# Start of a fused metaformer kernel: the first unit's normalisation divided among engines, and products of constants on TensorE

## The chip, the cores and the metric

The kernel runs on one core of one Trainium2 chip. The engines are PE (TensorE, matrix products and transposes into PSUM), DVE (VectorE), ACT (ScalarE), POOL (GpSimd) and SP (SyncE, which here only starts transfers). The metric is device time in microseconds. Times of a trace count from the start of its span.

## What is computed

Input x is (4, 128 channels, 128, 128), f32. The reference, cut to what matters:

```python
def _block(x, ...):                     # t: tokens x channels
    t = _ln(t, ln0_g, ln0_b)
    y1 = _ln(t, ln1_g, ln1_b)
    t = t + (sigmoid(y1) * y1) @ W_out.T
    y2 = _ln(t, ln2_g, ln2_b)
    wht = y2 @ W_whiten.T
    k = square(relu(wht @ W_key.T))
    r = sigmoid(wht @ W_recep.T)
    return t + r * (k @ W_value.T)

x = x + _block(_ln_c(x)) + _block(_ln_c(x) transposed in height and width)
t = tokens of x
t = t + experts(_ln_t(t))   # 64 experts, each takes its 8 best tokens of an image
```

A token's result in `_block` doesn't depend on its place, so both calls give the same and one is computed, its result doubled.

## The kernel before

The tokens are cut into 64 units of 1024 tokens (`UNITS`), eight groups of 128. A unit passes through stages that are skewed over the steps: in `step(i)` each engine works for unit i (keys and values), i+1 (called e: third normalisation and y2), i+2 (f: second normalisation turned, silu, att), i+3 (a: first normalisation's g0 and b0, second statistics), i+4 (d: first statistics and scaling), and for i-1 and i-2 on the way out. `run_steps` runs steps -4 to 65; most are in two hardware loops. Each engine's order of work is written out by hand, and the engines meet at semaphores only. The first four steps, in which few units are in flight, take the first 50 us.

The stages of the start, with the lines that the prediction follows:

- Statistics on DVE (L645). POOL makes var, rstd and, for the second normalisation, a shift from them (L358 to L365, small operations of 128x8).
- z0 = (x - mean) * rstd on DVE (L739, eight instructions). POOL multiplies by g0 (L383) and adds b0 (L386): t0.
- z1 = t0 * rstd + shift on ACT (L486, eight instructions: groups 0 to 3 at the end of one step, 4 to 7 in the next). PE turns z1 (L924 of z1_tok), ACT makes y1 (L518) and tanh (L524), DVE silu (L660), PE the product with W_out (L1012, "att"), DVE adds it to t0 (L731) and takes statistics.
- z2 = t1 * rstd on DVE (L651), turned by PE (L924 of work), split by ACT (y2_hi, L509) and DVE (y2_lo, L686) into two parts of less precision, and multiplied by the split key weights (L934).

Ahead of its steps PE folds the weights (L1018 to L1028), and ACT copies the folded weights out (L566 to L578). DVE makes the low half of the split weights (L749, `split_weights`) after step -3. PE waits for it before it starts any step:

```python
            pe.wait_ge(fold_ready, 8)
            pe.wait_ge(fold_lo, 1)
            run_steps(pe, step)
```

After the units come the picked tokens' experts (from about 1300 us).

Of the kernel before, what the change touches and what calls it, by code (L numbers as in the profile page):

```python
# [9 lines left out]
ALU = mybir.AluOpType  # L10
# [4 lines left out]
P = 128  # L15
BATCH, TOKENS = 4, 128 * 128
HALF = 512
# [33 lines left out]
LN_STEPS = {0: 2, 1: 4, 2: 2, 3: 2}  # L51

UNROLL = 4
LAST = (UNITS - 1, None)
PICK_PARTS = {0: ((0, TOPK),), 1: ((0, TOPK - 2), (TOPK - 2, TOPK))}
FOUND = ((0, 2), (2, TOPK))
Z1_FIRST = 4
# [6 lines left out]
def metaformer_kernel(nc, x, cst, wff, outs):  # L64
    ctx = ExitStack()
    with ctx:
# [3 lines left out]
        def sem(name):  # L70
            return ctx.enter_context(nc.semaphore(name))
# [136 lines left out]
        recep_done, recep_ready = sem("recep_done"), sem("recep_ready")  # L208
        key_done, relu_done, value_done = sem("key_done"), sem("relu_done"), sem("value_done")
        sq_done = sem("sq_done")  # L210
        rk_ready, rk_turned, x1_ready = sem("rk_ready"), sem("rk_turned"), sem("x1_ready")
        z3_parked = sem("z3_parked")
        z3_turned, tn_turned = sem("z3_turned"), sem("tn_turned")
# [15 lines left out]
        def at(u, d):  # L229
            return (u[0] + d, u[1])  # L230
# [4 lines left out]
        def real(u):  # L235
            return u[1] is not None or 0 <= u[0] < UNITS

        def wait(eng, s, u, per=1, k=None):

            v = per * u[0] + (per if k is None else k)  # L240
            if u[1] is not None:
                eng.wait_ge(s, u[1] * (UNROLL * per) + v)
            elif v > 0:
                eng.wait_ge(s, v)
# [123 lines left out]
        def _(pool):  # L368
# [7 lines left out]

            def step(i):
                d, a, f, e, b, c = at(i, 4), at(i, 3), at(i, 2), at(i, 1), at(i, -1), at(i, -2)
                if real(a):

                    wait(pool, z_ready[0], a)
                    wait(pool, t1_ready, at(a, -2), 2)
                    nc.gpsimd.tensor_tensor(out=z0, in0=z0, in1=gb0[:, 0:1, :].to_broadcast([P, GROUPS, P]),  # L383
                                            op=ALU.mult).then_inc(t0_steps, 1)
                    wait(pool, t0_steps, a, 2, 1)
                    nc.gpsimd.tensor_tensor(out=t0[:, a[0] % 2, :, :], in0=z0,  # L386
                                            in1=gb0[:, 1:2, :].to_broadcast([P, GROUPS, P]),
                                            op=ALU.add).then_inc(t0_steps, 1)
                if real(b):
                    ln(3, b)  # L390
                if real(a):
                    ln(1, a)
                if real(e):

                    wait(pool, t1_ready, e, 2)
                    wait(pool, x1_ready, at(e, -2), 2)
                    nc.gpsimd.tensor_tensor(out=res[:, e[0] % 2, :, :], in0=t1[:, e[0] % 2, :, :], in1=xt[:, e[0] % 4, :, :],  # L397
                                            op=ALU.add).then_inc(res_ready, 1)
                if real(d):
                    ln(0, d)  # L400
                if real(f):
                    ln(2, f)
                if i == (UNITS - 1, None):

                    gather(0)
                if real(c):

                    wait(pool, index_ready, c)
                    v = num(c) * TOPK
                    nc.gpsimd.tensor_copy(cval[:, bass.ds(v, TOPK)], mx[:, c[0] % 2, :]).then_inc(cand_kept, 1)  # L410
                    nc.gpsimd.tensor_copy(cidx[:, bass.ds(v, TOPK)], mi[:, c[0] % 2, :]).then_inc(cand_kept, 1)
# [60 lines left out]
        def _(act):  # L472
# [11 lines left out]
            def scale_z1(u, groups):  # L484
                for g in groups:
                    last = nc.scalar.activation(z1[:, g, :], t0[:, u[0] % 2, g, :], ACT.Identity,  # L486
                                                bias=shift1[:, g:g + 1], scale=rstd[1][:, g:g + 1])
                if g == GROUPS - 1:
                    last.then_inc(z_ready[1], 1)

            def step(i):
# [61 lines left out]
                if real(a):  # L553

                    wait(act, z1_turned, at(a, -1))
                    wait(act, ln_steps[1], a, LN_STEPS[1])
                    scale_z1(a, range(Z1_FIRST))


            act.wait_ge(cst_loaded, 16)  # L560
# [72 lines left out]
        def _(dve):  # L633
# [28 lines left out]
            def step(i):  # L662
# [17 lines left out]
                if real(e):  # L680

                    wait(dve, recep_done, at(e, -2), 2)
                    for h in range(2):
                        wait(dve, y2_ready, e, 2, h + 1)
                        w = slice(h * HALF, (h + 1) * HALF)
                        tt(y2_lo[:, e[0] % 2, w], ms[:, w], y2_hi[:, e[0] % 2, w].bitcast(F32),  # L686
                           ALU.subtract).then_inc(y2_lo_ready, 1)
                if real(d):
                    wait(dve, z_ready[0], at(d, -1))
                    wait_dma(dve, x_loaded[d[0] % 4], d, 4)  # L690
                    stats(0, xt[:, d[0] % 4, :, :])
                if real(a):
                    wait(dve, t0_steps, a, 2)
                    stats(1, t0[:, a[0] % 2, :, :])
                if real(b):
                    scale_rows(3, z3, x1[:, b[0] % 2, :, :], b)
                if real(f) and real(e):
# [36 lines left out]
                if real(d):  # L734

                    wait(dve, ln_steps[0], d, LN_STEPS[0])
                    wait(dve, t0_steps, a, 2)
                    for g in range(GROUPS):
                        last = ts(z0[:, g, :], xt[:, d[0] % 4, g, :], st[0][:, g, 1:2],  # L739
                                  rstd[0][:, g:g + 1], ALU.subtract, ALU.mult)  # L740
                    last.then_inc(z_ready[0], 1)


            dve.wait_ge(pool_const, 8)
# [157 lines left out]
        def _(pe):  # L902
# [40 lines left out]
            def value(i, ch, halves=(0, 1)):  # L943
# [7 lines left out]
                if halves[-1] == 1:  # L951
                    last.then_inc(value_done, 1)

            def step(i):


                f, e, b, c = at(i, 2), at(i, 1), at(i, -1), at(i, -2)
                if real(i):
                    key(i, 1)
                if real(i):  # L960
# [15 lines left out]
                    value(i, 2, (0,))  # L976
                if real(f):
                    wait(pe, z_ready[1], f)

                    turn_all(lambda g: z1[:, g, :], z1_turned, (y2_lo_ready, e))  # L980
                if real(i):
# [21 lines left out]
                if real(e):  # L1003
                    wait(pe, y2_ready, e, 2)
                    key(e, 0)
                if real(f):
                    wait(pe, silu_ready, f)

                    for h in (1, 0):
                        wait_first(h, (recep_ready, i), (y1_ready, f))  # L1010
                        for g in range(h * GROUPS // 2, (h + 1) * GROUPS // 2):
                            last = mm(ms[:, g * P:(g + 1) * P], sl[:, g * P:(g + 1) * P], col("w_out"),  # L1012
                                      start=True, stop=True)
                        last.then_inc(att_done, 1)
# [11 lines left out]
            mm(kps[1][:, 0:HID], centre[:, :], hid[:, 1, 0:HID], start=True, stop=True)  # L1026
            mm(kps[1][:, HID:HID + P], centre[:, :], hid[:, 1, HID:HID + P], start=True, stop=True)
            mm(kv[:, 0:EXPERTS], centre[:, :], col("gate_w"), start=True, stop=True).then_inc(fold_mm2, 1)  # L1028
            pe.wait_ge(fold_ready, 8)
            pe.wait_ge(fold_lo, 1)  # L1030
            run_steps(pe, step)


            pe.wait_ge(rowb_ready, 1)
# [120 lines left out]
```

## Time and profile before

| | us |
|---|---|
| median of 3 runs | 1421.91 |
| runs | 1425.05, 1421.91, 1419.47 |
| profiled execution | 1418.8 |
| its span | 1417.0 |
| PE busy | 1325.0 (94%) |
| DVE busy | 1255.2 (89%) |
| POOL busy | 1181.8 (83%) |
| ACT busy | 1147.8 (81%) |

The span is cut into 40 slices of 35 us on the page; in the first, PE is busy for 3 tenths and POOL for 6, and from the third to the 36th PE's digit is 9. The chain of work that ended last has 89% on PE. So the start is a stretch of its own: all engines depend on each other there, with one to three units in flight, and PE is idle more than half of it.

### The profile page before, as it was taken

To read this page: it belongs to the slowest core of one execution; us is meant where nothing else is said; L and a number is where in the kernel's file an instruction comes from. 1 tells how busy PE (TensorE), PEld (TensorE's weight loads), DVE (VectorE), ACT (ScalarE), POOL (GpSimd) and SP (SyncE) were. 2 spreads that over 40 slices of the span, in tenths; PEclk is the share of its full clock that TensorE was granted. 3 is DMA by queue.
4 is the path that set the end of the run, shared out by engine and by line. 5 is a ranking of instruction groups with operands and counts; after the bars stand their busy time and mean duration, and the time that the engine had idled before them with its cause. 6 is when DMAs were issued, how large, how long until landed. Compare 5 with 4: busy or idle time off the path is not lost.

```text
span 1417.0 us, 22646 instructions
## 1 busy us (share of the span) xinstructions
PE 1325.0 (94%) x6224; PEld 870.9 (61%) x6224; DVE 1255.2 (89%) x2726; ACT 1147.8 (81%) x1668; POOL 1181.8 (83%) x1015
## 2 busy tenths in 40 slices
PE   3899999999999999999999999999999999996592
PEld 2566766666666666666666666676666666662231
DVE  4699999999999999999999999999999999886762
ACT  3789888899888899888998888988889988874240
POOL 6899999999999999999999999999999999834204
PEclk9999999999999999999999999999999999997697
DMA  2163333233322333332333223333323332325690
GB/s 89 44 238 120 119 102 103 93 118 118 118 89 96 111 118 118 102 102 92 118 120 119 89 95 112 118 118 102 98 96 118 118 116 92 101 79 194 261 418 33
DMA packets 69609, 170.39 MB, mean 120 GB/s; under 512 B 8128, under 2 KB 40384, under 8 KB 65344
## 3 DMA queue, kind: packets, MB, share of 16 engines
q1 hardware_dynamic: 68544, 167.81, 34.4%
q0 software_dynamic: 1024, 2.10, 0.5%
q8 instruction: 18, 0.29, 0.1%
q14 instruction: 23, 0.19, 0.0%
HBM read 102.24 MB, written 67.63 MB: 120 GB/s over the span
## 4 chain that ended last, share of the span: by engine, by line
PE 89%; DVE 3%; DMA 2%; POOL 2%; issue 2%; ACT 1%; SPq 0%; POOLq 0%; DVEq 0%; ACTq 0%
PE kv L949 31%; PE key L934 25%; PE misc L924 12%; PE misc L1012 8%; PE misc L934 6%; PE misc L993 5%; DMA expert_weights<-wff_dram 2%; POOL rstd L362 1%; PE misc L1076 1%; PE kv L1052 1%; DVE stats L645 1%; POOL out_dram L465 1%; DVE work L739 0%; DMA x_tok<-out_dram,rows 0%; DVE work L651 0%
## 5 line engine op out<-in xcount | busy, mean ns | idle before, releaser
L949 PE MATMUL kv<-hidden,constants 128*128 128x512 f32 x1024 | 497.9, 599 | 2.1 <-ACT hidden L482 2.1
L362 POOL TENSOR_TENSOR rstd<-var,minus_half 128x8 f32<-128x8 f32 x256 | 423.5, 1654 | 15.0
L477 ACT ACTIVATE hidden<-key,bias_key_recep 128x1024 f32<-128x1024 f32 x256 | 282.8, 1105 | 49.7 <-PE key L934 49.7
L949 PEld LDWEIGHTS kv<-hidden,constants 128*128 128x128 f32 x1024 | 180.9, 189 | 166.1 <-issue 113.8
L482 ACT ACTIVATE hidden<-hidden 128x1024 f32<-128x1024 f32 x256 | 271.3, 1060 | 8.1
L358 POOL TENSOR_TENSOR var<-stats,eps_of_sums 128x8 f32<-128x8 f32 x256 | 171.4, 670 | 104.4 <-DVE stats L645 98.5
L934 PE MATMUL key<-y_chan_hi,w_key_recep_hi 128*128 128x512 f32 x512 | 217.9, 426 | 0.0
L486 ACT ACTIVATE z_tok<-t_tok,shift,rstd 128x128 f32<-128x128 f32 x512 | 208.9, 479 | 7.5 <-POOL shift L365 7.5
L383 POOL TENSOR_TENSOR work<-work,g_b_twice 128x1024 f32<-128x1024 f32 x64 | 204.5, 3195 | 6.5 <-DVE work L739 5.2
L934 PE MATMUL key<-y_chan_lo,w_key_recep_hi 128*128 128x512 f32 x512 | 201.6, 394 | 0.0
L934 PE MATMUL key<-y_chan_hi,w_key_recep_lo 128*128 128x512 f32 x512 | 200.9, 392 | 0.0
L645 DVE BATCH_NORM_STATS2 stats<-x_tok 128x6 f32<-128x256 f32 x512 | 183.0, 420 | 2.1 <-DMA x_tok<-x_dram 2.1
L645 DVE BATCH_NORM_STATS2 stats<-t_tok 128x6 f32<-128x256 f32 x512 | 181.7, 419 | 3.5 <-POOL t_tok L386 3.5
L924 PEld LDWEIGHTS misc<-ident,work 128*128 128x128 f32 x1032 | 121.9, 142 | 81.1 <-issue 64.0
L386 POOL TENSOR_TENSOR t_tok<-work,g_b_twice 128x1024 f32<-128x1024 f32 x64 | 153.7, 2401 | 5.0
L397 POOL TENSOR_TENSOR residual_tok<-t_tok,x_tok 128x1024 f32<-128x1024 f32 x64 | 152.3, 2380 | 0.0
L924 PE MATMUL misc<-ident,work 128*128 128x128 f32 x1032 | 136.3, 276 | 11.4 <-DVE work L651 8.0
L739 DVE TENSOR_SCALAR work<-x_tok,stats,rstd 128x128 f32<-128x128 f32 x512 | 138.8, 345 | 8.4 <-POOL rstd L362 8.2
L542 ACT ACTIVATE work<-misc,bias_key_recep 128x512 f32<-128x512 f32 x128 | 87.2, 689 | 66.1 <-PE misc L934 65.9
L686 DVE TENSOR_TENSOR y_chan_lo<-misc,y_chan_hi 128x512 fp32r<-128x512 f32 x128 | 82.5, 686 | 59.4 <-ACT y_chan_hi L509 59.2
L1012 PEld LDWEIGHTS misc<-constants,work 128*128 128x128 f32 x1024 | 125.6, 194 | 10.8 <-DVE work L660 5.9
L1012 PE MATMUL misc<-constants,work 128*128 128x128 f32 x1024 | 126.4, 277 | 4.8 <-DVE work L660 4.8
(160 smaller groups left out, 2044.6 us busy)
## 6 DMA issues: line engine op xcount, KB each, us to landing
x_tok<-x_dram SPq DMA_DIRECT2D x64, 512.0 KB, 3.9
out_dram<-x_tok SPq DMA_DIRECT2D x64, 512.0 KB, 3.4
z_parked_rows<-z_blocks SPq DMA_DIRECT2D x252, 128.0 KB, 3.5
work<-z_parked_rows SPq DMA_DIRECT2D x63, 512.0 KB, 3.4
expert_weights<-wff_dram SPq DMA_DIRECT2D x16, 1024.0 KB, 11.3
work<-wff_dram SPq DMA_DIRECT2D x8, 1024.0 KB, 16.7
hidden<-wff_dram SPq DMA_DIRECT2D x4, 1024.0 KB, 11.4
x_tok<-wff_dram SPq DMA_DIRECT2D x4, 1024.0 KB, 11.0
```

What stands on the lines that cost most here:

```text
L358: tt(out=var, in0=stat[:, :, 2], in1=eps_sum[:, n, 0:width], op=ALU.add).then_inc(s, 1)
L362: tt(out=rs, in0=var, in1=g_half[:, 0:width], op=ALU.pow).then_inc(s, 1)
L383: nc.gpsimd.tensor_tensor(out=z0, in0=z0, in1=gb0[:, 0:1, :].to_broadcast([P, GROUPS, P]), op=ALU.mult).then_inc(t0_steps, 1)
L386: nc.gpsimd.tensor_tensor(out=t0[:, a[0] % 2, :, :], in0=z0, in1=gb0[:, 1:2, :].to_broadcast([P, GROUPS, P]), op=ALU.add).then_inc(t0_step ...
L477: nc.scalar.activation(hid[:, ch, :], kps[ch % 2][:, :], ACT.Relu, bias=bias_kr[:, ch:ch + 1]).then_inc(relu_done, 1)
L482: nc.scalar.activation(hid[:, ch, :], hid[:, ch, :], ACT.Square).then_inc(sq_done, 1)
L486: last = nc.scalar.activation(z1[:, g, :], t0[:, u[0] % 2, g, :], ACT.Identity, bias=shift1[:, g:g + 1], scale=rstd[1][:, g:g + 1])
L645: last = nc.vector.bn_stats(st[n][:, g:g + 2, :].rearrange("p a s -> p (a s)"), pair(src, g))
L924: last = turn(ms[:, g * P:(g + 1) * P], src(g), ident[:, :])
L934: last = mm(dst[:, h * HALF:(h + 1) * HALF], wt[:, w:w + P], y[:, i[0] % 2, h * HALF:(h + 1) * HALF], start=(n == 0), stop=(n == 2))
L949: last = mm(kv[:, h * HALF:(h + 1) * HALF], col("w_value")[:, ch * P:(ch + 1) * P], hid[:, ch, h * HALF:(h + 1) * HALF], start=(ch == 0), ...
L1012: last = mm(ms[:, g * P:(g + 1) * P], sl[:, g * P:(g + 1) * P], col("w_out"), start=True, stop=True)
```

## The change

Four things, all at the start; the loops are untouched.

- DVE multiplies unit 0's z0 by g0 and adds b0 (`d == FIRST`, at the end of step -4). POOL skips both for unit 0. In step -3 DVE takes the second statistics of unit 0 before the first ones of unit 1; before, it was the other way round.
- DVE scales z1's groups 0 to 3 of unit 0, as soon as POOL's shift is there. ACT scales groups 4 to 7 only. PE's turn waits for both (`z1_first`).
- PE waits for the folded and split weights after step -2 instead of ahead of all steps.
- `keep_warm(n)` multiplies constants (the identity and W_value, 128x512 f32) into a half of the kv tile that nobody reads: two ahead of unit 0's first turn, four between that turn and att, six ahead of unit 0's second turn.

```diff
+                if d == FIRST:
+                    dve.wait_ge(fold_ready, 2)
+                    dve.wait_ge(z_ready[0], 1)
+                    tt(z0, z0, gb0[:, 0:1, :].to_broadcast([P, GROUPS, P]), ALU.mult).then_inc(t0_steps, 1)
+                    dve.wait_ge(t0_steps, 1)
+                    tt(t0[:, 0, :, :], z0, gb0[:, 1:2, :].to_broadcast([P, GROUPS, P]), ALU.add).then_inc(t0_steps, 1)
...
+                if a == FIRST:
+
+                    dve.wait_ge(ln_steps[1], LN_STEPS[1])
+                    for g in range(Z1_FIRST):
+                        last = ts(z1[:, g, :], t0[:, 0, g, :], rstd[1][:, g:g + 1], shift1[:, g:g + 1], ALU.mult, ALU.add)
+                    last.then_inc(z1_first, 1)
...
+            def keep_warm(n):
+
+                for _ in range(n):
+                    mm(kv[:, HALF:UNIT], ident[:, :], col("w_value"), start=True, stop=True)
...
+                if f == FIRST:
+                    keep_warm(2)
+                if e == FIRST:
+                    keep_warm(6)
...
                     wait(pe, z_ready[1], f)
+                    if f == FIRST:
+                        pe.wait_ge(z1_first, 1)
...
+                if f == FIRST:
+                    keep_warm(4)
...
-            pe.wait_ge(fold_ready, 8)
-            pe.wait_ge(fold_lo, 1)
-            run_steps(pe, step)
+
+            def folded():
+                pe.wait_ge(fold_ready, 8)
+                pe.wait_ge(fold_lo, 1)
+
+            run_steps(pe, step, {-2: folded})
```

DVE at the start, before (stats0 and rstd0 belong to the first normalisation, stats1 and rstd1 to the second; work is z0 here):

```order
L645 BN_STATS stats0<-x_tok 128x6 x4
L739 TENSOR_SCALAR work<-x_tok,stats0,rstd0 128x128 x8
L645 BN_STATS stats0<-x_tok 128x6 x4
L645 BN_STATS stats1<-t0_tok 128x6 x4
L739 TENSOR_SCALAR work<-x_tok,stats0,rstd0 128x128 x8
L749 TENSOR_TENSOR w_key_recep_lo<-w_key_recep,w_key_recep_hi 128x640
L660 SCALAR_TENSOR_TENSOR work<-work 128x1024
```

And DVE in the same place now (lines have moved by some numbers):

```order
L647 BN_STATS stats0<-x_tok 128x6 x4
L750 TENSOR_SCALAR work<-x_tok,stats0,rstd0 128x128 x8
L756 TENSOR_TENSOR work<-work,g0_b0_twice 128x1024
L758 TENSOR_TENSOR t0_tok<-work,g0_b0_twice 128x1024
L647 BN_STATS stats1<-t0_tok 128x6 x4
L647 BN_STATS stats0<-x_tok 128x6 x4
L704 TENSOR_SCALAR z1_tok<-t0_tok,rstd1,shift1 128x128 x4
L750 TENSOR_SCALAR work<-x_tok,stats0,rstd0 128x128 x8
L766 TENSOR_TENSOR w_key_recep_lo<-w_key_recep,w_key_recep_hi 128x640
L662 SCALAR_TENSOR_TENSOR work<-work 128x1024
```

DVE has three groups more: the two passes, and four scalings that stand ahead of the scaling of unit 1.

PE from the end of the folding to the first key products, before:

```order
L1028 MATMUL kv<-constants,centre 128x64
L924 MATMUL misc<-ident,z1_tok 128x128 x8
L1012 MATMUL misc<-constants,work 128x128 x8
L924 MATMUL misc<-ident,work 128x128 x8
L924 MATMUL misc<-ident,z1_tok 128x128 x8
L934 MATMUL key0<-y2_chan_hi,w_key_recep_hi 128x512
```

PE in the same place now:

```order
L1058 MATMUL kv<-constants,centre 128x64
L974 MATMUL kv<-constants,ident 128x512 x2
L941 MATMUL misc<-ident,z1_tok 128x128 x8
L974 MATMUL kv<-constants,ident 128x512 x4
L1042 MATMUL misc<-constants,work 128x128 x8
L974 MATMUL kv<-constants,ident 128x512 x6
L941 MATMUL misc<-ident,work 128x128 x8
L941 MATMUL misc<-ident,z1_tok 128x128 x8
L951 MATMUL key0<-y2_chan_hi,w_key_recep_hi 128x512
```

The twelve products stand in three places, each ahead of work that waits for another engine.

## Rows read from the trace of the kernel before

**Rows 1.** Waits of PE, 50 to 1300 us: waiter, releaser, total, times, longest.
```profile
PE misc L924 <- DVE x_tok L676: 1.3, 1, 1.3
```

**Rows 2.** Timeline of PE, 0 to 75 us: start, us, instruction, idle before.
```profile
15.60 0.53 PE L1028 MATMUL kv<-constants,centre 128*128 128x64 f32 x2
23.39 1.94 PE L924 MATMUL misc<-ident,z_tok 128*128 128x128 f32 x8 [7.27 <-DVE w_key_recep_lo L749]
29.06 3.78 PE L1012 MATMUL misc<-constants,work 128*128 128x128 f32 x16 [3.73 <-DVE work L660]
39.24 1.97 PE L924 MATMUL misc<-ident,work 128*128 128x128 f32 x8 [6.39 <-DVE work L651]
42.71 1.94 PE L924 MATMUL misc<-ident,z_tok 128*128 128x128 f32 x8 [1.50 <-DVE y_chan_lo L686]
...
48.29 2.05 PE L1012 MATMUL misc<-constants,work 128*128 128x128 f32 x16 [1.08 <-DVE work L660]
```

**Rows 3.** The same view: the first product, two products and a turn later.
```profile
7.13 2.08 PE L1018 MATMUL key<-constants 128*128 128x512 f32 x2 [7.13 <-DMA constants<-cst_dram]
...
51.55 1.88 PE L949 MATMUL kv<-hidden,constants 128*128 128x512 f32 x4
...
59.50 1.04 PE L924 MATMUL misc<-ident,z_tok 128*128 128x128 f32 x8
```

**Rows 4.** Timeline of POOL, 0 to 50 us.
```profile
12.37 2.34 POOL L386 TENSOR_TENSOR t_tok<-work,g_b_twice 128x1024 f32<-128x1024 f32 x1
16.25 0.20 POOL L358 TENSOR_TENSOR var<-stats,eps_of_sums 128x8 f32<-128x8 f32 x1 [1.54 <-DVE stats L645]
...
18.30 0.20 POOL L365 TENSOR_TENSOR shift<-neg_mean,rstd 128x8 f32<-128x8 f32 x1
...
18.75 1.64 POOL L362 TENSOR_TENSOR rstd<-var,minus_half 128x8 f32<-128x8 f32 x1
22.64 2.86 POOL L383 TENSOR_TENSOR work<-work,g_b_twice 128x1024 f32<-128x1024 f32 x1 [2.26 <-DVE work L739]
25.58 2.34 POOL L386 TENSOR_TENSOR t_tok<-work,g_b_twice 128x1024 f32<-128x1024 f32 x1
31.75 0.20 POOL L358 TENSOR_TENSOR var<-stats,eps_of_sums 128x8 f32<-128x8 f32 x1 [3.82 <-DVE stats L645]
...
36.11 1.81 POOL L362 TENSOR_TENSOR rstd<-var,minus_half 128x8 f32<-128x8 f32 x1
```

**Rows 5.** Timeline of DVE, 0 to 50 us.
```profile
7.66 2.14 DVE L739 TENSOR_SCALAR work<-x_tok,stats,rstd 128x128 f32<-128x128 f32 x8 [2.08 <-POOL rstd L362]
...
20.42 2.14 DVE L739 TENSOR_SCALAR work<-x_tok,stats,rstd 128x128 f32<-128x128 f32 x8 [4.25 <-POOL rstd L362]
...
27.69 1.31 DVE L660 SCALAR_TENSOR_TENSOR work<-work 128x1024 f32<-128x1024 f32 x1 [4.40 <-ACT work L524]
...
30.26 1.40 DVE L645 BATCH_NORM_STATS2 stats<-t_tok 128x6 f32<-128x256 f32 x4
...
37.96 1.23 DVE L651 TENSOR_TENSOR work<-t_tok,rstd 128x1024 f32<-128x1024 f32 x1
```

**Rows 6.** Timeline of ACT, 0 to 50 us.
```profile
17.34 0.23 ACT L578 ACTIVATE w_gate_centred<-kv 128x64 f32<-128x64 f32 x1
18.61 3.19 ACT L486 ACTIVATE z_tok<-t_tok,shift,rstd 128x128 f32<-128x128 f32 x8 [1.03 <-POOL shift L365]
```

**Rows 7.** Timelines of DVE, then of POOL, 46 to 110 us.
```profile
71.92 3.40 DVE L651 TENSOR_TENSOR work<-t_tok,rstd 128x1024 f32<-128x1024 f32 x1
...
71.85 2.38 POOL L383 TENSOR_TENSOR work<-work,g_b_twice 128x1024 f32<-128x1024 f32 x1
74.31 3.22 POOL L386 TENSOR_TENSOR t_tok<-work,g_b_twice 128x1024 f32<-128x1024 f32 x1
```

**Rows 8.** A stretch (each engine's busy time, PEclk, DMA share, GB/s); PE's timeline there.
```profile
1290.00:1295.00 5.00, 2.27 (x12) 1.38 (x10) 2.95 (x9) 2.03 (x4) 3.78 (x5) 0.85 0.79 216
...
1292.90 1.46 PE L924 MATMUL misc<-ident,work 128*128 128x128 f32 x8 [2.10 <-DVE work L722]
```

More of the change, by code:

```diff
@@ L53 @@
 UNROLL = 4
-LAST = (UNITS - 1, None)
+FIRST, LAST = (0, None), (UNITS - 1, None)
 PICK_PARTS = {0: ((0, TOPK),), 1: ((0, TOPK - 2), (TOPK - 2, TOPK))}
@@ L210, in metaformer_kernel @@
         sq_done = sem("sq_done")
+        z1_first = sem("z1_first")
         rk_ready, rk_turned, x1_ready = sem("rk_ready"), sem("rk_turned"), sem("x1_ready")
@@ L378, in step @@
                 d, a, f, e, b, c = at(i, 4), at(i, 3), at(i, 2), at(i, 1), at(i, -1), at(i, -2)
-                if real(a):
+                if real(a) and a != FIRST:
                     wait(pool, z_ready[0], a)
@@ L556, in step @@
                     wait(act, ln_steps[1], a, LN_STEPS[1])
-                    scale_z1(a, range(Z1_FIRST))
+                    if a != FIRST:
+                        scale_z1(a, range(Z1_FIRST))
             act.wait_ge(cst_loaded, 16)
@@ L687, in step @@
                            ALU.subtract).then_inc(y2_lo_ready, 1)
+                if a == FIRST:
+                    wait(dve, t0_steps, a, 2)
+                    stats(1, t0[:, a[0] % 2, :, :])
                 if real(d):
@@ L691, in step @@
                     stats(0, xt[:, d[0] % 4, :, :])
-                if real(a):
+                if real(a) and a != FIRST:
                     wait(dve, t0_steps, a, 2)
                     stats(1, t0[:, a[0] % 2, :, :])
+                if a == FIRST:
+                    dve.wait_ge(ln_steps[1], LN_STEPS[1])
+                    for g in range(Z1_FIRST):
+                        last = ts(z1[:, g, :], t0[:, 0, g, :], rstd[1][:, g:g + 1], shift1[:, g:g + 1], ALU.mult, ALU.add)
+                    last.then_inc(z1_first, 1)
                 if real(b):
```

## The prediction

> **What bounds the kernel now.** I read the page's engine shares first, then who waits for whom on PE, then the timeline of the first 50 us engine by engine. From 50 us on PE hardly waits: its transposes waited once for 1.3 us before the last units [rows 1]. Whatever gets PE into that stretch earlier should come off the end one for one, and nothing inside the loop changes. The first 50 us are different. PE waits there four times: 7.27 us for the low half of the split weights, 3.73 us for the silu of unit 0, 6.39 us for the third scaling of unit 0, then 1.50 us [rows 2]. So the question is by how much the row at 39.24, the transposes of unit 0 for the key products, moves; what follows it hangs on it through y2, the turn of unit 1 and its silu.
>
> In the same rows a turn of eight blocks takes 1.94 us and sixteen att records take 3.78 us; in the steady part the same turn takes 1.04 us, and a 512-column f32 product 0.86 us (two in 1.88) against 2.08 us for the very first one [rows 2, 3]. PE runs at the lower of its two levels (1.2 GHz) at first and at the upper (2.4 GHz) later; the column PEclk prints 1.00 throughout the start, so it is the durations that tell.
>
> **The change, part by part.** All times are those of the profiled execution.
>
> 1. Unit 0's g0 and b0 passes. POOL's second pass ends at 12.37 + 2.34 = 14.71 us [rows 4]. DVE ends its scaling of unit 0 at 7.66 + 2.14 = 9.80 [rows 5]. No row shows DVE doing such a pass; the nearest is a 128x1024 operation of two SBUF operands, 1.23 us [rows 5]. Bounds: 1.2 us, or POOL's 2.34 us if broadcasting were dear. I take 1.23, same engine and size. POOL is idle then. So t0 of unit 0 is there at about 12.3; its statistics (1.43, as in the row of 30.26) end at 13.8, and POOL starts the variance at 13.9 instead of 16.25 [rows 4]: **2.35 us earlier**. Unit 1's statistics, now behind those of unit 0, end at 15.2, before POOL asks for them. POOL's shift is ready at 18.5 - 2.35 = 16.15; unit 1's rstd at 18.05; DVE scales unit 1 from 18.1 to 20.2 instead of from 20.42 [rows 5]; POOL's first pass of unit 1 starts at 20.3 instead of 22.64 [rows 4].
>
> 2. Half of z1 by DVE. Eight scalings take ACT 3.19 us, 0.40 each; ACT's last folding ends at 17.57 [rows 6], so its four end at 19.2. DVE's four (0.27 each by its own scalings) run from 16.2 to 17.3, in time in which it would wait for POOL anyway. ACT is now last, held by folding and no longer by POOL; without DVE's half it would end at 20.8.
>
> 3. The late wait and two products. PE no longer waits for the low weights. Its folding ends at 16.13 [rows 2]; two products follow. At the low level they take 3.4 to 3.8 us and end at 19.5 to 19.9, less if the clock rises among them. PE has then been busy since 13.3 without a gap. In the row at 48.29 the att of unit 1 took 2.05 us after 4.5 us of work and a gap of 1.08 [rows 2], so I take it as risen by the turn. The turn starts at about 19.4 instead of 23.39 and takes 1.04 instead of 1.94: it ends at 20.4 to 20.6, not 25.33, **4.8 us earlier**.
>
> 4. Silu of unit 0. From the turn's end to DVE's start it is 27.69 - 25.33 = 2.36 us (two ACT passes), so it is ready at 22.8 to 23.0. There it meets POOL's passes of unit 1. At 71.92 DVE's operation on two SBUF operands, issued 0.07 us after a POOL pass, took 3.40 us, and ended 1.1 us after that pass; the next POOL pass then took 3.22 instead of 2.4, ending 2.2 us after DVE's [rows 7]. They take turns, whole operations each. POOL's first pass (2.86) ends at 23.16; silu runs until 24.25; POOL's second pass, otherwise done at 25.6, ends at 26.45 instead of 27.92. Only 1.5 us of the gain are left there.
>
> 5. Att of unit 0 and four products. The products end at 20.5 + 4 x 0.86 = 24.0, just ahead of silu: they cost nothing at the upper level. Att runs 24.3 to 26.3. It isn't the last thing waited for: DVE goes through unit 2's statistics to 25.6, then waits for POOL's pass of unit 1. Those statistics end at 27.9 instead of 31.66, and POOL, which handled them at 31.75, does so at 28.0: **3.75 us earlier**. DVE's two t1 additions and third statistics end at 30.7, before POOL reaches them at 32.1.
>
> 6. POOL's row of small operations from there to the third rstd is unchanged (31.75 to 36.11 + 1.81 = 37.92, that is 6.17 us): it ends at 34.2. DVE's third scaling follows as before, and PE's turn starts at 35.5 instead of 39.24.
>
> 7. Six products. They end at 26.3 + 6 x 0.86 = 31.5, 4.0 us before that turn. They fill time but don't reach it. A gap of 2.10 us and a turn behind it were enough in the tail for the granted clock to fall to half during 1290 to 1295 (mean 0.85) [rows 8]. So I expect the clock to be down again around 35.5, and the turns of unit 0 and 1 at 1.94 as now; on average some 0.3 us are kept.
>
> The Trainium skill, "TensorE: Matmul & The Clock Gate", section "Why this matters for your kernels", warns that an idle gap between bursts takes PE back to the low rate. That speaks against the six products here, and by it the sum stays at 3.75.
>
> Sum: 3.75 + 0.3 = about 4.0 us. Everything after 39.24 moves as a block; x loads and expert weights are released by the same work and move with it. The profiled execution took 1418.8 us (span 1417.0 and 1.8 around it), so 1414.8 on its scale. The median of the three runs is 3.1 us above it; on that scale I give **1417.9 us**.
>
> **Rivals.**
> - *A cold turn.* If PE isn't at the upper level at 19.5, the turn ends at 21.5 and silu is ready at 23.8, after POOL's second pass began at 23.24. Silu then waits for it (25.6), ends at 26.7, unit 1's statistics at 29.3: the gain is 2.35 us, 1419.6. For it: no row shows the clock rise that early. Against it: six unbroken microseconds of products.
>
> The Trainium skill, same page, "Part 4: PE-mode transpose", says that the full clock doesn't engage for transposes, by which the turn would be 1.94 us even after the two products. The 1.04 us turn speaks against that as a general rule [rows 3].
> - *The clock holds, or the engines don't take turns.* Without the blocking of step 4 POOL's pass ends at 25.6 and PE's turn moves by 4.6. If the clock also outlives the gap, both turns take 0.9 us less; the second is cut to 0.4, since unit 2's statistics keep DVE until just before silu: 5.9 us, 1416.0. Against it: rows 7 and 8.
> - *The 1.3 us wait vanishes too.* It comes from the collision at 71.9, where POOL came first by 0.07 us [rows 1, 7]. Both sides start from the same statistics, so I expect it to repeat. If not, 5.3 to 7.2 us: 1414.7 to 1416.6.
> - *Slower: the products stand in the way.* If PE stays low all the time, the turn ends at 21.6, four products at 28.4, att at 32.2, and six products (1.71 each) at 42.5, after which the turn may start: 3.3 us later than 39.24, 1425.2 us. It is slower from the point at which six products take over 7 us, so all of them low. Against it: by 24 us PE will have been busy for 10 us.
> - *It doesn't do what it says:* the order on the engines shows that it does; only whether the products hold the clock is open, which is in the cases above.
>
> **How the numbers follow.** The forecast case 0.50, cold turn 0.17, clock holds or no blocking 0.20, the vanished wait 0.08, slower 0.05. A measurement here can tell about 0.5%, 7.1 us, from no change; three runs lie 5.6 us apart. Every case but the far end of one lies within 7.1 us of 1421.9. With the scatter of two medians: faster 0.12, same 0.85, slower 0.03. The range is from 5.9 us of gain and 3.5 of scatter, 1412.5, to 2.35 of gain and 3 of scatter, 1422.5; the slower rival is left out.
>
> **What would show it.** Unit 0's variance on POOL at 13.9; first turn on PE at 19.4, lasting 1.0; silu on DVE lengthened past 23.16, and POOL's second pass of unit 1 lengthened to over 3 us, ending near 26.4; PE's turn for the keys at 35.5, with about 4 us idle before it and 1.9 us long. Wrong would be: a first turn of 1.9 us; no idle time before the row at 35.5 (products too long); PE's rows shifted by other than 4 us at 50 us; or a shift at 50 us that is not found at the end.

## The result and the profile after

| | before | changed |
|---|---|---|
| median, us (5 runs each) | 1421.46 | 1414.06 |
| lowest to highest | 1417.39 to 1425.05 | 1412.85 to 1416.55 |
| profiled execution | 1418.8 | 1414.06 |
| its span | 1417.0 | 1412.3 |

The ratio is 0.9963, 95% interval 0.9948 to 0.9978: 0.37% or 5.3 us faster, clear of no change. The two medians are 7.4 apart, the spans 4.7. Timed again with the other kernels of the last set, the changed kernel gave 1413.14 (8 runs) against 1418.64 (13 runs), 0.9967 (0.9950 to 0.9984).

The changed kernel's timeline of PE, the same stretch as [rows 2] (start, us, instruction, idle before it and what ended that):

```profile
16.29 3.57 PE L974 MATMUL kv<-constants,ident 128*128 128x512 f32 x4
19.69 1.08 PE L941 MATMUL misc<-ident,z_tok 128*128 128x128 f32 x8
20.61 3.60 PE L974 MATMUL kv<-constants,ident 128*128 128x512 f32 x8
24.46 2.05 PE L1042 MATMUL misc<-constants,work 128*128 128x128 f32 x16 [0.25 <-DVE work L662]
26.35 5.32 PE L974 MATMUL kv<-constants,ident 128*128 128x512 f32 x12
35.63 1.09 PE L941 MATMUL misc<-ident,work 128*128 128x128 f32 x8 [3.97 <-DVE work L653]
38.23 1.94 PE L941 MATMUL misc<-ident,z_tok 128*128 128x128 f32 x8 [1.50 <-DVE y_chan_lo L688]
...
43.82 2.05 PE L1042 MATMUL misc<-constants,work 128*128 128x128 f32 x16 [1.08 <-DVE work L662]
45.62 0.47 PE L951 MATMUL key<-y_chan_hi,w_key_recep_hi 128*128 128x512 f32 x1
```

(Each of these f32 products leaves two records, so x12 are six products.) The first turn starts at 19.69 instead of 23.39 and takes 1.08; unit 0's second turn starts at 35.63 instead of 39.24. Six products (5.32 us) lie in the gap before it and 3.97 us stay empty. The last row is the first key product of the first loop step. Before, it stood at 50.10:

```profile
50.10 0.47 PE L934 MATMUL key<-y_chan_hi,w_key_recep_hi 128*128 128x512 f32 x1
```

So the start is 4.48 us shorter. From that product to the last unit's transposes PE needs 1242.91 us (1242.80 before), and from there to the end of the span it is 123.8 us (124.1 before): the shift of the start is found at the end.

What POOL and DVE did, to lay beside [rows 4] and [rows 5]. First the timeline of POOL:

```profile
14.08 0.20 POOL L359 TENSOR_TENSOR var<-stats,eps_of_sums 128x8 f32<-128x8 f32 x1 [6.38 <-ACT bias_key_recep L573]
...
20.45 2.87 POOL L384 TENSOR_TENSOR work<-work,g_b_twice 128x1024 f32<-128x1024 f32 x1 [2.26 <-DVE work L750]
23.40 3.21 POOL L387 TENSOR_TENSOR t_tok<-work,g_b_twice 128x1024 f32<-128x1024 f32 x1
28.15 0.20 POOL L359 TENSOR_TENSOR var<-stats,eps_of_sums 128x8 f32<-128x8 f32 x1 [1.53 <-DVE stats L647]
```

And of DVE:

```profile
9.98 1.23 DVE L756 TENSOR_TENSOR work<-work,g_b_twice 128x1024 f32<-128x1024 f32 x1
11.24 1.23 DVE L758 TENSOR_TENSOR t_tok<-work,g_b_twice 128x1024 f32<-128x1024 f32 x1
...
23.14 1.27 DVE L662 SCALAR_TENSOR_TENSOR work<-work 128x1024 f32<-128x1024 f32 x1 [2.03 <-ACT work L525]
...
26.65 1.42 DVE L647 BATCH_NORM_STATS2 stats<-t_tok 128x6 f32<-128x256 f32 x4 [0.91 <-POOL t_tok L387]
```

DVE's passes took 1.23 us each. Silu fell between POOL's two passes of unit 1, and the second was drawn out to 3.21 us, so unit 1's statistics waited 0.91 us for it.

The granted clock, by stretches of the changed kernel (stretch, each engine's busy time, PEclk, DMA share, GB/s):

```profile
33.00:36.00 3.00, 0.36 (x3) 0.37 (x4) 2.58 (x7) 0.67 (x2) 2.70 (x2) 1.00 0.00 0
36.00:39.00 3.00, 1.50 (x11) 1.29 (x10) 1.60 (x4) 1.09 (x2) 2.92 (x2) 0.60 0.00 0
...
42.00:45.00 3.00, 1.92 (x12) 1.20 (x12) 1.22 (x1) 2.70 (x4) 2.92 (x4) 0.76 0.03 5
```

The clock did fall behind the empty 4 us, but only after unit 0's turn (1.09 us) and before unit 1's (1.94). It reads 0.50 from 39 to 42 us. Further on nothing has changed: PE's wait of 1.3 us in the second loop step is there again.

```profile
71.58 1.16 PE L941 MATMUL misc<-ident,work 128*128 128x128 f32 x8 [1.31 <-DVE x_tok L678]
```

(L678 is what DVE does right behind its third scaling, which took 3.38 us here.)

### The profile page after: what moved, and what is told of

Its sections match the earlier page's. It is cut to its first block, busy times and chain, and to the rows that moved or that the text cites. A ratio compares the mean times of both kernels' runs of the same rounds, so it can differ in the third digit from the quotient of the medians.

```text
span 1412.3 us, 22696 instructions
## 1 busy us (share of the span) xinstructions
PE 1333.9 (94%) x6248; PEld 873.2 (62%) x6248; DVE 1258.1 (89%) x2732; ACT 1146.3 (81%) x1664; POOL 1178.2 (83%) x1013
## 4 chain that ended last, share of the span: by engine, by line
PE 89%; POOL 3%; DVE 3%; DMA 2%; issue 2%; ACT 1%; SPq 0%; POOLq 0%; DVEq 0%; ACTq 0%
PE kv L966 31%; PE key L951 24%; PE misc L941 12%; PE misc L1042 8%; PE misc L951 6%; PE misc L1021 5%; DMA expert_weights<-wff_dram 2%; PE kv L1085 1%; POOL x_tok L445 1%; POOL out_dram L466 1%; PE misc L1109 1%; POOL rstd L363 1%; DVE t_tok L795 0%; DMA constants<-cst_dram 0%; PE key L1099 0%
```

## The experiments

The theory: three things set the start. POOL's two passes of unit 1 and DVE's operations on two SBUF operands take turns by whole operations; the g0 and b0 passes give 2.3 us; and the products act through the clock alone. The rivals: that DVE and POOL share, that the products and the late wait carry the change, or that the products stand in PE's way. Two starts that differ by 0.3 us or less are taken as equal. What follows is read from single profiled executions, except where a table gives medians; the times of all of them stand in a table at the end of this section.

**Without the six products.**

```diff
-                if e == FIRST:
-                    keep_warm(6)
```

> The changed kernel without the six products ahead of unit 0's second turn. If they only fill idle time and the clock falls behind them anyway: that turn still starts at 35.6 us (35.63 in the changed kernel), but takes 1.9 instead of 1.1 us, so everything from unit 1's first turn on (38.23) is 0.85 us later, and the key products of the first loop step start at 46.5 instead of 45.6. Rival (six products matter as time, PE was held by them): the turn starts earlier than 35.6. Rival (they matter for more than one turn): the start of the key products moves by over 1.5 us.

Its timeline of PE:

```profile
35.83 1.94 PE L941 MATMUL misc<-ident,work 128*128 128x128 f32 x8 [9.32 <-DVE work L653]
39.28 1.94 PE L941 MATMUL misc<-ident,z_tok 128*128 128x128 f32 x8 [1.50 <-DVE y_chan_lo L688]
44.87 3.76 PE L1040 MATMUL misc<-constants,work 128*128 128x128 f32 x16 [1.09 <-DVE work L662]
48.30 0.55 PE L951 MATMUL key<-y_chan_hi,w_key_recep_hi 128*128 128x512 f32 x1
```

The turn is where it was, and takes 1.94: the products neither hold it nor bring it forward. But the third row was in nobody's sum. Unit 1's att ran on the low clock (3.76 instead of 2.05), and the key products of the first loop step start at 48.3, 2.7 later than with the six products. One unit further on DVE met POOL, as in [rows 7]: with att late, DVE's second addition to t1 started at 48.66 instead of 45.91 and POOL's last variance at 50.78 instead of 48.21, so that POOL came to its g0 pass together with DVE's third scaling. DVE, then POOL:

```profile
52.90 3.37 DVE L653 TENSOR_TENSOR work<-t_tok,rstd 128x1024 f32<-128x1024 f32 x1
...
52.83 2.36 POOL L384 TENSOR_TENSOR work<-work,g_b_twice 128x1024 f32<-128x1024 f32 x1
```

PE waited 1.5 us more for it. The one profiled execution took 1418.43 us, against 1414.06 of the changed kernel and 1419.33 of the kernel before beside it. The rows of the start show 4.2 us of the difference (2.7 and 1.5). That the whole differs by about as much is in part chance: at the last unit's transposes this execution is 5.6 us later, and its tail is 1.4 us shorter. Of the two rivals to a worth of 0.85 us the second holds: the start moves by over 1.5 us, in this execution.

**Without the two products.**

```diff
-                if f == FIRST:
-                    keep_warm(2)
```

> The changed kernel without the two products ahead of unit 0's first turn. Theory (cold turn, and DVE and POOL take turns): PE waits from 16.5 to 19.7, the turn takes 1.9 instead of 1.1 us, silu is ready at 24.0 instead of 23.1, after POOL's second pass of unit 1 began at 23.4, so DVE's silu lasts until 26.8 and unit 0's second turn starts at 37.0 instead of 35.6. Rival (DVE and POOL share): silu takes 1.2 us, the second turn starts at 35.6 or up to 0.9 later.

DVE's silu and POOL's passes in its timelines, then PE:

```profile
23.53 3.06 DVE L662 SCALAR_TENSOR_TENSOR work<-work 128x1024 f32<-128x1024 f32 x1 [2.65 <-ACT work L525]
...
23.16 2.34 POOL L387 TENSOR_TENSOR t_tok<-work,g_b_twice 128x1024 f32<-128x1024 f32 x1
...
36.81 1.97 PE L941 MATMUL misc<-ident,work 128*128 128x128 f32 x8 [2.96 <-DVE work L653]
```

As the theory had it. The first turn started at 19.20 and was cold (1.97), silu came 0.37 us after POOL's second pass had begun, took 3.06 us, and ended 1.1 us after that pass. The second turn starts at 36.8. This is the "cold turn" of the rivals, made on purpose. Here too unit 1's att ran on the low clock (3.79), and DVE's third scaling was caught behind POOL's pass in the first loop step (3.37, PE waits 1.50). With ten of the twelve products left, this execution took 1420.84 us, more than the kernel before beside it (1419.33).

**POOL does unit 0's passes again.**

```diff
-                if d == FIRST:
...
-                    tt(z0, z0, gb0[:, 0:1, :].to_broadcast([P, GROUPS, P]), ALU.mult).then_inc(t0_steps, 1)
-                    dve.wait_ge(t0_steps, 1)
-                    tt(t0[:, 0, :, :], z0, gb0[:, 1:2, :].to_broadcast([P, GROUPS, P]), ALU.add).then_inc(t0_steps, 1)
```

> The changed kernel with unit 0's g0 and b0 passes back on POOL, and the old order of DVE's statistics. By the sum the passes are worth 2.35 us at POOL's variance (16.4 instead of 14.1). PE's two products then end well ahead of the first turn (22.0 instead of 19.7), a gap of 2 us. If the blocking between DVE and POOL eats the same in both, unit 0's second turn starts at 38.0 instead of 35.6. If it starts at 36.6 or earlier, the passes are worth less than half of what the sum gave them.

Measured: POOL's variance at 16.19 us, the second turn at 37.76, 2.13 later than in the changed kernel. The first turn starts only 0.6 later, at 20.25: I had expected 22.0, but ACT's four scalings, not the statistics, are what PE waits for, and they moved less. That reached nobody, because silu (at 23.71, 2.81 long) was caught by POOL's first pass, which ended at 25.44, and ran 1.1 us past that end; POOL sets the pace here.

**DVE's passes alone, in the kernel before.** The same lines added to it, and POOL's skipped; no products, ACT scales all of z1, and PE waits for the split weights first.

> The kernel before with unit 0's g0 and b0 passes on DVE and nothing else of the change: no products, ACT scales all of z1, PE waits for the split weights first. Theory: POOL's variance at 14.1 instead of 16.25, PE's first turn at 21.3 instead of 23.4 and cold (1.94 us), silu after POOL's second pass, unit 0's second turn at 36.9 to 37.0 instead of 39.24: a gain of 2.3 us, over half of the whole. Rival (the products and the late wait carry the change): a gain under 1 us.

```profile
21.06 1.94 PE L934 MATMUL misc<-ident,z_tok 128*128 128x128 f32 x8 [4.99 <-DVE w_key_recep_lo L759]
...
36.90 1.97 PE L934 MATMUL misc<-ident,work 128*128 128x128 f32 x8 [6.69 <-DVE work L652]
```

The second turn starts 2.34 us earlier than before, and the key products of the first loop step too (47.76 instead of 50.10). One part, two operations, gives about half of the 4.5 us.

**ACT scales all of z1.**

```diff
-                    if a != FIRST:
-                        scale_z1(a, range(Z1_FIRST))
+                    scale_z1(a, range(Z1_FIRST))
...
```

(DVE's four scalings and PE's wait for them are taken out in the lines left out here.)

> The changed kernel with all eight scalings of z1 of unit 0 on ACT. ACT ends at 21.2 us instead of 19.6, so the first turn starts at 21.3 instead of 19.7, warm (1.1). Silu is ready at 24.7, over 1 us after POOL's second pass of unit 1 began at 23.4. By the taking of turns silu waits for that pass to end (25.8), and unit 0's second turn starts at 37.0: 1.4 later. Without it the delay would pass straight to silu, but POOL's t0 of unit 1 would be there at 25.8 too, and the turn would start at 35.6 or before.

```profile
21.19 1.09 PE L934 MATMUL misc<-ident,z_tok 128*128 128x128 f32 x8 [1.76 <-ACT z_tok L487]
...
36.96 1.09 PE L934 MATMUL misc<-ident,work 128*128 128x128 f32 x8 [2.98 <-DVE work L652]
```

Unlike the second experiment this turn is late but warm, and the second turn ends up in the same place. So it isn't the clock as such that costs the 1.3 us, but silu behind POOL's pass (silu at 24.64, 2.08 long). DVE's half brings the first turn 1.5 us forward, and that is worth 1.3 us at the second one. The late wait for the split weights was never taken back by itself. In the changed kernel DVE ends the split weights at 21.1, so a PE that waited for them would start its turn about as late as here; that is argued, not run.

**No products at all, and ten instead of six**, both timed.

```diff
-                    keep_warm(6)
+                    keep_warm(10)
```

> The changed kernel without any of its twelve products. At the start, by the taking of turns between DVE and POOL: first turn at 19.7 us, cold (1.9), silu caught behind POOL's second pass, unit 0's second turn at 37.0 instead of 35.6, 2.2 us of the 3.6 us gain left there. If the products' worth is only that, the median lies 1.4 us over the changed kernel's, some 0.25 to 0.3% under the kernel before. If the products also spare unit 1's att a cold run, which cost 1.7 us there and a further wait of 1.5 us in the first loop step when the six were out, it depends on when the clock rises, the runs scatter more (over 5 us, as the kernel before), and the median lies 3 or more over the changed kernel's.

> The changed kernel with ten products in place of six ahead of unit 0's second turn; they end at 35.1, just ahead of its start at 35.6. If it is the idle time of 4 us that lets the clock fall, it stays up from 19 us on: both following turns take 1.1, unit 1's silu comes 0.9 us earlier, the key products of the first loop step start at 44.8 instead of 45.6, and the runs scatter less, since no phase of the clock is left. Rival (turns don't hold the clock up): it falls after the second turn all the same, and nothing changes. Rival (too long): PE's turn starts later than 35.6.

(The lines are those of the second; in the first, all three calls of `keep_warm` are left out.)

| | median | runs | ratio to before (95%) |
|---|---|---|---|
| before, same rounds | 1419.39 | 20, 1417.01 to 1425.59 | |
| no products | 1417.01 | 12, 1414.88 to 1420.18 | 0.9977 (0.9963 to 0.9992) |
| ten for six | 1414.51 | 9, 1412.41 to 1415.46 | 0.9961 (0.9946 to 0.9975) |

PE without products:

```profile
37.16 1.94 PE L941 MATMUL misc<-ident,work 128*128 128x128 f32 x8 [6.58 <-DVE work L653]
```

With DVE's half and the late wait but no products the second turn is no earlier than with the passes alone (36.90), and with products but without DVE's half it is no earlier either (36.96). The last 1.3 us, to 35.63, come only when both bring silu ahead of POOL's second pass. Of the median 2.4 us remain without products, as the passes gave. Beside it in the same rounds, the kernel with ten for six lies 2.5 us lower, with hardly any overlap of the runs (1412.41 to 1415.46 against 1414.88 to 1420.18). So the products do bring something, and it lies between my two expectations. The ratios put the changed kernel (0.9963 and 0.9967) 1.4 to 2.0 us under this one, but it was timed in other rounds and each ratio is known to about 2 us, so for the twelve this is an estimate. The runs without products scatter by 5.3 us, as my second expectation had it, but those of the changed kernel scatter by 3.7 in one set and 7.9 in the other, so that the twelve make the times steadier is not shown. The ten didn't do what I thought. PE with ten products:

```profile
26.34 8.75 PE L974 MATMUL kv<-constants,ident 128*128 128x512 f32 x20
35.63 1.09 PE L941 MATMUL misc<-ident,work 128*128 128x128 f32 x8 [0.54 <-DVE work L653]
38.23 1.16 PE L941 MATMUL misc<-ident,z_tok 128*128 128x128 f32 x8 [1.50 <-DVE y_chan_lo L688]
...
43.03 3.56 PE L1042 MATMUL misc<-constants,work 128*128 128x128 f32 x16 [2.26 <-DVE work L662]
46.35 0.48 PE L951 MATMUL key<-y_chan_hi,w_key_recep_hi 128*128 128x512 f32 x1
```

Both turns are warm, as expected, and att of unit 1 comes 0.8 us earlier. But the clock fell later instead, in the stretch from 42 to 45 us (mean PEclk 0.64), behind a wait of 2.26 us, and att ran cold. What was gained at the turns was lost at att, and the key products start 0.7 later than in the changed kernel. DVE and POOL didn't meet this time: DVE's third scaling started at 51.40, POOL's pass at 51.57. Within the intervals the two are the same.

**DVE does unit 1's passes as well**, so that POOL has nothing long to do beside silu.

```diff
-                if d == FIRST:
+                if d in (FIRST, SECOND):
+                    n = d[0]
...
-                if real(a) and a != FIRST:
+                if real(a) and a not in (FIRST, SECOND):
```

> The changed kernel with unit 1's g0 and b0 passes by DVE as well, so that POOL has no long operation while DVE does unit 0's silu; the split weights are made ahead of unit 1's scaling, and unit 1's second statistics ahead of unit 2's first. If POOL's two passes of unit 1 (and the taking of turns with silu) set the pace, t0 of unit 1 is there at 23.4 instead of 26.6, POOL's variance of unit 1 starts at 26.0 instead of 28.15, and unit 0's second turn at 33.5 instead of 35.6. Rival (another chain is nearly as late): under 1 us earlier.

DVE, POOL and PE there:

```profile
23.37 1.22 DVE L662 SCALAR_TENSOR_TENSOR work<-work 128x1024 f32<-128x1024 f32 x1
...
26.00 0.20 POOL L359 TENSOR_TENSOR var<-stats,eps_of_sums 128x8 f32<-128x8 f32 x1 [7.92 <-DVE stats L647]
...
33.48 1.09 PE L943 MATMUL misc<-ident,work 128*128 128x128 f32 x8 [1.63 <-DVE work L653]
```

26.00 and 33.48 against the expected 26.0 and 33.5. The key products start at 43.31, 2.3 earlier than in the changed kernel. POOL's passes of unit 1 were the next link of the chain, and the rival that something else is nearly as late falls.

**POOL waits for DVE's third scaling** in the first two loop steps.

```diff
                     wait(pool, t1_ready, at(a, -2), 2)
+                    if i in ((0, None), (1, None)):
+                        wait(pool, z_ready[2], e)
```

> The changed kernel in which POOL, in the first two loop steps, starts its g0 pass only after DVE's third scaling. If the two take turns by whole operations and the 1.3 us wait of PE at about 71.5 comes from POOL being first by 0.07 us, DVE's scaling there takes 1.2 instead of 3.4 us, PE's wait is gone, and everything after is 1.3 us earlier. Rival (POOL then is late and its own work holds others up): PE waits elsewhere for 1 us or more.

DVE, then POOL, where they met at 71.9 before:

```profile
68.30 1.23 DVE L655 TENSOR_TENSOR work<-t_tok,rstd 128x1024 f32<-128x1024 f32 x1
...
69.70 2.37 POOL L386 TENSOR_TENSOR work<-work,g_b_twice 128x1024 f32<-128x1024 f32 x1 [1.50 <-DVE work L655]
72.14 2.38 POOL L389 TENSOR_TENSOR t_tok<-work,g_b_twice 128x1024 f32<-128x1024 f32 x1
```

The scaling takes 1.23 us instead of 3.4 and PE's wait is gone. POOL begins later, but its two passes then take 4.8 us from the start of one to the end of the other, instead of 5.7 [rows 7], undisturbed. Counted from the first key product of the loop steps (46.46), PE is 1.6 us earlier right behind this place. At the last unit's transposes (1288.51) it is 1242.05 us instead of 1242.91, so 0.9 us are left, or 0.6 against the changed kernel's other profiled execution (1242.67). The loop itself isn't the same length each time: in the nine executions that have the meeting at 71.9 and none in the first loop step, this stretch took 1242.7 to 1243.8 us.

**The changed kernel again, and all that helped together.**

```diff
-                    keep_warm(6)
+                    keep_warm(7)
...
+                if e == FIRST:
+                    keep_warm(1)
...
                     key(e, 0)
+                if e == FIRST:
+                    keep_warm(2)
```

(the one product behind unit 0's second turn, the two ahead of unit 1's att; beside these lines the last two experiments' edits.)

> The changed kernel again, on the same chip and in the same rounds as the others of this set. If the profile's 4.5 us at the start are the whole gain, the median lies 4 to 5 us under the kernel before (ratio 0.997). If the twelve products also cut the runs in which unit 1's att falls on the low clock, the median lies 5 to 6 us under it (0.996) and the runs of before reach further up than these.

> All that helped, together: unit 1's g0 and b0 passes by DVE too, POOL waiting for DVE's third scaling in the first two loop steps, seven products instead of six ahead of unit 0's second turn, one behind it and two ahead of unit 1's att, so that PE has no long stretch without a product. Expected: second turn at 33.5 us, both turns at 1.1, the key products of the first loop step at 42.6 to 43.3 instead of 45.6, the 1.3 us wait in the second loop step gone, so 3.5 to 4 us under the changed kernel, the median 9 us under the kernel before (ratio 0.9935). Rival (the gains don't add): less than 2 us under the changed kernel.

| | median | runs | ratio to before (95%) |
|---|---|---|---|
| before, same rounds | 1418.64 | 13, 1417.35 to 1423.16 | |
| changed kernel | 1413.14 | 8, 1411.81 to 1419.71 | 0.9967 (0.9950 to 0.9984) |
| all together | 1409.17 | 6, 1408.52 to 1410.05 | 0.9932 (0.9920 to 0.9944) |

All together are 9.5 us under the kernel before and 4.0 under the changed one, as expected, and their runs lie within 1.5 us. The changed kernel is 5.5 us under the kernel before here, and its eight runs reach from 1411.81 to 1419.71. What the added products give apart from the two other edits was not run. PE of that kernel:

```profile
33.09 1.09 PE L945 MATMUL misc<-ident,work 128*128 128x128 f32 x8 [0.78 <-DVE work L655]
34.02 1.02 PE L978 MATMUL kv<-constants,ident 128*128 128x512 f32 x2
35.69 1.16 PE L945 MATMUL misc<-ident,z_tok 128*128 128x128 f32 x8 [0.64 <-DVE y_chan_lo L690]
...
38.07 1.88 PE L978 MATMUL kv<-constants,ident 128*128 128x512 f32 x4
40.49 2.05 PE L1050 MATMUL misc<-constants,work 128*128 128x128 f32 x16 [0.55 <-DVE work L664]
42.30 0.48 PE L955 MATMUL key<-y_chan_hi,w_key_recep_hi 128*128 128x512 f32 x1
```

No wait of PE in these rows is over 0.8 us, PEclk is 1.00 in each stretch from 30 to 48 us, and the key products start at 42.3, 7.8 us earlier than before. The wait in the second loop step is gone, but a new one of 1.45 us stands in the first, for DVE's third scaling. PE, DVE, POOL:

```profile
50.22 1.09 PE L945 MATMUL misc<-ident,work 128*128 128x128 f32 x8 [1.45 <-DVE work L655]
...
39.22 1.23 DVE L664 SCALAR_TENSOR_TENSOR work<-work 128x1024 f32<-128x1024 f32 x1
...
39.26 1.25 POOL L359 TENSOR_TENSOR var<-stats,eps_of_sums 128x8 f32<-128x8 f32 x1 [1.55 <-DVE stats L649]
```

Silu of unit 1 began just ahead of POOL's variance, which took 1.25 instead of 0.2 us. POOL is busy from there to the rstd that DVE's scaling needs. Besides, its chain begins 3.0 us ahead of the first key product instead of 3.8, since PE is earlier now and POOL less so. How much of the 1.45 us is due to either was not run apart.

The repeated changed kernel shows how the clock differs from one execution to the next: its second turn took 1.97 instead of 1.09, PEclk having begun to fall in the stretch from 33 to 36 us (0.94), and its key products began at 46.49 instead of 45.62. The constants landed 0.6 us earlier and the first turn began at 19.05, but that brought nothing: silu started at 22.51, took 1.89 us and ended at 24.40, as in the other execution (24.41), because both times it had to outlast POOL's first pass.

All profiled executions, in us (second turn: its start; att: that of unit 1, 2.05 on the high clock; key products: start of those of the first loop step; whole: the time of that execution):

| | second turn | att | key products | whole |
|---|---|---|---|---|
| before | 39.24 | 2.05 | 50.10 | 1418.8 |
| changed | 35.63 | 2.05 | 45.62 | 1414.06 |
| changed, again | 35.62 | 2.05 | 46.49 | 1413.10 |
| without the six | 35.83 | 3.76 | 48.30 | 1418.43 |
| without the two | 36.81 | 3.79 | 49.31 | 1420.84 |
| POOL does the passes | 37.76 | 2.05 | 47.85 | 1416.11 |
| passes alone | 36.90 | 2.05 | 47.76 | 1416.33 |
| ACT scales all of z1 | 36.96 | 2.05 | 46.94 | 1414.74 |
| no products | 37.16 | 2.05 | 48.00 | 1416.99 |
| ten for six | 35.63 | 3.56 | 46.35 | 1412.41 |
| DVE does unit 1 too | 33.48 | 2.05 | 43.31 | 1410.99 |
| POOL waits | 35.59 | 2.05 | 46.46 | 1412.80 |
| all together | 33.09 | 2.05 | 42.30 | 1409.19 |

The whole follows the key products, but not one for one. The changed kernel started its key products 0.9 us later the second time and was 1.0 us shorter, because its tail behind the last unit's transposes took 122.0 us instead of 123.8. Over all these executions the tail took 121.5 to 124.1 us, and no run shows why. So a difference of 2 us between two single times shows nothing by itself, and it is the starts that are compared.

## Why the prediction came out as it did

The time was forecast at 1417.9 in a range of 1412.5 to 1422.5, within 0.5% of before; it is 1414.06, faster by 0.37%. On the scale of the profiled execution the forecast was 4.0 us less, and the spans differ by 4.7. So of the 3.8 us between 1417.9 and 1414.06 only 0.7 are the sum. The other 3.1 were added to get from the profiled 1418.8 to the median of three runs, and that median lay high: over 20 and 13 later runs the kernel before had 1419.39 and 1418.64.

1. *Passes by DVE, 2.35 us.* Right. POOL's variance moved from 16.25 to 14.08, less by 0.2 because DVE's chain starts 0.1 later in this execution and its two operations have short gaps. Alone they give 2.34 at the second turn. The 1.23 us for a pass was borrowed from another operation of the same size, and fitted.
2. *Half of z1 by DVE.* It ran from 16.36 to 17.48, in DVE's waiting time, as costed. Taking it back costs 1.3 us.
3. *Late wait and two products.* First turn forecast at 19.4 and 1.04 long; it was 19.69 and 1.08. The constants landed 0.37 us later in this execution (PE starts at 7.50 instead of 7.13), and the two products (3.57 us) end together with ACT's scalings (19.63), so they don't hold the turn up. The clock rose in time in all eight further profiled executions that had these two products (turns of 1.05 to 1.10 us). The Trainium skill's statement in "TensorE: Matmul & The Clock Gate", "Part 4: PE-mode transpose", that the full clock doesn't engage for transposes, is not what these turns show: eight blocks took 1.08 us behind products and 1.97 without.
4. *Silu and POOL take turns.* Right in kind; in this execution silu came 0.2 us before the end of POOL's first pass, where the forecast had 0.2 to 0.4. The second pass was to end at 26.45 and ended at 26.61. Without the two products, and with ACT scaling all of z1, the order was the other one, at 1.2 to 1.3 us more; with POOL's passes out of the way, 2.1 us less.
5. to 6. *Statistics and POOL's row.* Unit 1's statistics by POOL at 28.15 (28.0), the second turn at 35.63 (35.5), so 3.61 us earlier instead of 3.75.
7. *Six products, 0.3 us.* This is the term that was mis-sized. That they end 4 us early and the clock falls was right. It fell later than I had it, so unit 0's second turn was warm (1.09 instead of 1.97), which brings unit 1's turn 0.87 us forward, and with step 6 that is 4.48 in all instead of 4.0. This is partly luck: in the second execution of the same kernel that turn was cold (1.97), as forecast, and the start was 3.61 us shorter. The forecast lies between the two. More important, I priced only the two turns. Ahead of unit 1's att PE has a fifth wait, 1.08 us [rows 2], which the prediction left out. The first two experiments show what hangs on the att behind it: where it still ran on the low clock it took 1.7 us more, and then DVE and POOL collided once more (1.5 us). Att alone doesn't decide it: with ten products it was cold without a collision. In the start the six were worth 4.2 us in the one execution without them, not 0.3. Over many runs that is less: the sum gave the twelve together 1.65 us (4.0 less 2.35), the ratios give 1.4 to 2.0, each known to about 2 us. Whether the runs of before at 1421 to 1425 had a cold att is open, since only profiled executions show it; its profiled execution, at 1418.8, had a warm one.

The slower rival, products in the way, is refuted by the first experiment: with or without six products, the turn starts at the same time (35.63 and 35.83). The wait of 1.3 us repeated, as forecast.

## What to carry over

In a start-up with few units in flight, follow the chain from engine to engine and ask at each link which engine is idle: moving 128x1024 elementwise passes from POOL to an idle DVE halved them (2.35 to 1.23 us) and gave half of the gain. Products of constants should be counted by the time to the next real instruction, gap by gap up to the dense part; filling one gap moves the fall of the clock to the next. A part can be worth nothing alone and 1.3 us together with another, if both are needed to get ahead of a third engine's operation; so take parts back one by one from the whole, too. Where DVE and POOL take turns, who comes first by 0.1 us can be worth 1 to 2 us, so fix the order by a wait, and look for the next meeting that this makes.

## What the runs showed of the hardware

- A POOL operation of 0.2 us took 1.25 us when DVE's operation on two SBUF operands had begun 0.04 us before. A DVE operation of 1.2 us took 1.3 to 3.4 when a POOL pass was ahead, the more the more of the pass was left, and ended 1.1 us after that pass each time (read in eight executions). Making POOL wait on purpose shortened its own second pass from 3.2 to 2.4 us.
- The granted clock fell behind empty stretches of 4 us, and also where PE waited 1.5 us, worked, and waited 2.3 us (ten products). With everything together it read 1.00 in every stretch from 30 us to 1284.5, and until the last of PE's waits in it, at 1282.7, none was over 1.45 us.
- Ahead of the last unit's transposes PE waits 2.10 us in each of the 13 executions. The turn behind it took anything from 1.09 to 1.97 us: behind the same wait the clock was down before the turn, fell during it, or held to its end.
- One kernel's clock fell at different points of its start in two executions, before the second turn in one and after it in the other.
